# The reciprocal of the softmax sum goes to the partitions through device memory

### What is the reference?

```python
x = x + moe(x)                                   # 2 x 512 tokens, 128 channels, 8 experts, top 2, and a shared one
xn = layernorm(x, g_in)
q = (xn @ Wq) split in 16 heads of 64; k, v = halves of (xn @ Wkv)     # k and v shared by all heads
sim = q @ k.T * 64**-0.5 + bias[h]               # with one null key and value in front; causal, and masked keys
attn = softmax(sim)                              # over 513 columns
x = x + layernorm((attn @ v) joined over heads @ Wo, g_out)
```

### Which lines change?

For all steps but the last, SyncE writes the 1,024 reciprocals of a step to scratch in device memory, one float each, in the order head, token, and reads them back with one broadcast for each head into 64 partitions of `inv_wide`. The write stands in the SP queue ahead of the query copies of a step, the read-back behind them. VectorE's `normalise` waits for the read-back. The transpose, the selector matmuls and both ScalarE copies go, as do the split on GpSimd and the building of the selector. The last step keeps a path on TensorE: GpSimd repeats each reciprocal 64 times along the free axis, and four transposes put that into `X_BANK`.

```diff
         # SyncE
+            def inverse_out(p, b):
+                sp.wait_ge(inv_ok, ordinal(p, b) + 1)
+                if p > 0:
+                    sp.wait_ge(inv_in[b], 32 * p)
+                sp.dma_start(inv_dram[b].rearrange("h t p -> p (h t)"), inv_sum[:, b, :],
+                             allow_slow_non_contiguous=True).then_inc(inv_out[b], 16)
+
+            def inverse_in(p, b):
+                sp.wait_ge(inv_out[b], 16 * p + 16)
+                if p > 0:
+                    sp.wait_ge(head_ok, ordinal(p - 1, b) + 1)
+                for h in range(2):
+                    sp.dma_start(inv_wide[h * D:(h + 1) * D, b, :],
+                                 inv_dram[b, h:h + 1].rearrange("a t p -> a (t p)").broadcast_to([D, S])).then_inc(inv_in[b], 16)
...
             def body(p, par, j):
-                if p + 1 >= PAIRS:
-                    return
                 for b in range(B):
-                    copy_queries(p + 1, b)
+                    one = back(p, b, 1)
+                    by_dma = one and one != (PAIRS - 1, B - 1)
+                    if by_dma:
+                        inverse_out(*one)
+                    if p + 1 < PAIRS:
+                        copy_queries(p + 1, b)
+                    if by_dma:
+                        inverse_in(*one)
                 if p + 2 < PAIRS:
...
         # GpSimd
-                pool.tensor_copy(inv_split[:, b, 0:R], inv_sum[:, b, :]).then_inc(inv_hi_ok, 1)
-                pool.wait_ge(inv_hi_ok, n + 1)
-                pool.tensor_tensor(inv_split[:, b, R:2 * R], inv_sum[:, b, :], inv_split[:, b, 0:R].bitcast(f32),
-                                   ALU.subtract).then_inc(inv_split_ok, 1)
+                if (p, b) == (PAIRS - 1, B - 1):
+                    pool.tensor_copy(inv_rep[:].rearrange("p t (h d) -> p h t d", h=2),
+                                     inv_sum[:, b, :].rearrange("p (h t) -> p h t", h=2).unsqueeze(3).broadcast_to([P, 2, QT, D])).then_inc(inv_rep_ok, 1)
...
         # ScalarE
-                        if last and i == 4:
-                            act.wait_ge(invT_ps, ordinal(*last) + 1)
-                            nc.scalar.activation(inv_T[:, last[1], :], X_BANK[0:2 * R, 0:P], ACT.Copy).then_inc(invT_ok, 1)
-                        if two and i == 0:
-                            act.wait_ge(wide_ps, ordinal(*two) + 1)
+                        if two == (PAIRS - 1, B - 1) and i == 0:
+                            act.wait_ge(wide_ps, 1)
+                            act.wait_ge(head_ok, ordinal(*two) - 1)
                             nc.scalar.activation(inv_wide[:, two[1], :], X_BANK[:], ACT.Copy).then_inc(wide_ok, 1)
...
         # VectorE, normalise
-                dve.wait_ge(wide_ok, ordinal(p, b) + 1)
+                if (p, b) == (PAIRS - 1, B - 1):
+                    dve.wait_ge(wide_ok, 1)
+                else:
+                    dve.wait_ge(inv_in[b], 32 * p + 32)
...
         # TensorE
-                nc.tensor.transpose(X_BANK[0:2 * R, 0:P], inv_split[:, b, :].bitcast(f32), ident[:]).then_inc(invT_ps, 1)
...
                 for t in range(QT):
-                    last = mm(X_BANK[:, cols(t)], row_of_r[:, t, :], inv_T[:, b, :])
+                    last = nc.tensor.transpose(X_BANK[:, cols(t)], inv_rep[:, t, :], ident[:])
...
-                        if i == 3 and one and not drain:
-                            inverse_T(*one)
...
-                        if i == 4 and one and not drain:
-                            inverse_wide(*one)
```

More of the change, by code:

```diff
@@ L89, in moe_then_attention_program @@
         pick_r = sb("pick_r", [32 + E, EP, P], f32r)
-        row_of = sb("row_of", [2 * R, QT, P])
-        row_of_r = sb("row_of_r", [2 * R, QT, P], f32r)
         minus_half = sb("minus_half", [P, QT])
@@ L163, in moe_then_attention_program @@
         inv_sum = sb("inv_sum", [P, B, R])
-        inv_split = sb("inv_split", [P, B, 2 * R], f32r)
-        inv_T = sb("inv_T", [2 * R, B, P], f32r)
+        inv_rep = sb("inv_rep", [P, QT, 2 * D])
+        inv_dram = nc.dram_tensor("inv_dram", [B, 2, QT, P], f32, kind="Internal").ap()
         inv_wide = sb("inv_wide", [P, B, S])
@@ L182, in sems @@
             return [sem(x) if n is None else [sem(f"{x}_{i}") for i in range(n)] for x in names.split()]
-        const_step, ident_ok, earlier_ok, pick_ok, row_of_ok = sems("const_step ident_ok earlier_ok pick_ok row_of_ok")
+        const_step, ident_ok, earlier_ok, pick_ok = sems("const_step ident_ok earlier_ok pick_ok")
         leaky_ok, vw_step, wkv_split_ok, null_prod_ok = sems("leaky_ok vw_step wkv_split_ok null_prod_ok")
         wq_hi_ok, wq_split, rstd_ok, gap_ok, sum_ok = sems("wq_hi_ok wq_split rstd_ok gap_ok sum_ok")
-        inv_hi_ok, inv_split_ok, nullp_ok = sems("inv_hi_ok inv_split_ok nullp_ok")
+        inv_rep_ok, nullp_ok = sems("inv_rep_ok nullp_ok")
+        inv_out, inv_in = sems("inv_out inv_in", B)
         bias_ok, null_now_ok = sems("bias_ok null_now_ok", 2)
@@ L192, in moe_then_attention_program @@
         xnT_ps, k_ps, v_ps, nout_ps, fin_zero = sems("xnT_ps k_ps v_ps nout_ps fin_zero")
-        s_ps, t_ps, pv_ps, invT_ps, wide_ps, wo_ps, npT_ps, null_ps = sems("s_ps t_ps pv_ps invT_ps wide_ps wo_ps npT_ps null_ps")
+        s_ps, t_ps, pv_ps, wide_ps, wo_ps, npT_ps, null_ps = sems("s_ps t_ps pv_ps wide_ps wo_ps npT_ps null_ps")
         xT_a, expo_ok, wTh_ok, xnTh_ok, kh_ok = sems("xT_a expo_ok wTh_ok xnTh_ok kh_ok")
-        exp_ok, evac_a, nexp_ok, invT_ok, wide_ok, npT_ok = sems("exp_ok evac_a nexp_ok invT_ok wide_ok npT_ok")
+        exp_ok, evac_a, nexp_ok, wide_ok, npT_ok = sems("exp_ok evac_a nexp_ok wide_ok npT_ok")
         dve_step, warm_ok, zero_ok, xT_v, small_ok, logit_ok, weight_ok = sems("dve_step warm_ok zero_ok xT_v small_ok logit_ok weight_ok")
@@ L404, in _ @@
             split_wq(1, 1)
[L406 to L409, removed]
             causal(0, 0)
@@ L420, in _ @@
             rstd_of(4, slice(QT + QT // 2, U))
-            pool.tensor_copy(row_of_r[:], row_of[:]).then_inc(row_of_ok, 1)
             first_null(1)
@@ L1054, in weigh_values, with inverse_wide @@
                 last.then_inc(pv_ps, 1)
[L1056 to L1065, removed]
-                nc.tensor.transpose(X_BANK[0:2 * R, 0:P], inv_split[:, b, :].bitcast(f32), ident[:]).then_inc(invT_ps, 1)
[L1068 to L1072, removed]
+            def inverse_wide():
+                pe.wait_ge(inv_rep_ok, 1)
                 for t in range(QT):
-                    last = mm(X_BANK[:, cols(t)], row_of_r[:, t, :], inv_T[:, b, :])
+                    last = nc.tensor.transpose(X_BANK[:, cols(t)], inv_rep[:, t, :], ident[:])
                 last.then_inc(wide_ps, 1)
@@ L1145, in body @@
                         if drain and (b, i) == (0, 3):
-                            inverse_T(*one)
-                        if drain and (b, i) == (0, 4):
-                            inverse_wide(*one)
+                            inverse_wide()
                         if i >= 3 and one:
@@ L1154, in body @@
                             pe.wait_ge(wq_split, p + 1)
-                            if any_step(p, b, 2):
-                                pe.wait_ge(wide_ok, ordinal(p, b) - 1)
+                            if p > 0:
+                                pe.wait_ge(qlo_ok[1 - b], p + b)
+                            elif b == 1:
+                                pe.wait_ge(qlo_ok[0], 1)
                             else:
```

### Where does the old version spend its time?

The page is one execution under the profiler, slowest core; times in us unless marked ns, Lnnn a source line. Parts: engine busy times, 40 slices in busy tenths (PEclk is TensorE's granted clock), DMA queues, the critical chain, the costliest instruction groups (busy, mean ns, idle before and its releaser), DMA issues.

```text
span 224.8 us, 4379 instructions
## 1 busy us (share of the span) xinstructions
PE 211.0 (94%) x1366; PEld 155.7 (69%) x1366; DVE 158.2 (70%) x475; ACT 136.8 (61%) x391; POOL 53.6 (24%) x176
## 2 busy tenths in 40 slices
PE   6987999998799999999999999999999999999980
PEld 2664786977668577776868577776868577776750
DVE  5798989567877584867658584767657584865385
ACT  2724214227987686777777676867778686777320
POOL 6380145121401410141033014011501310110111
PEclk9979999999999999999999999999999999999995
DMA  5899000000628725960874496177628726000003
GB/s 146 214 223 359 16 0 0 3 0 1 141 57 181 226 54 130 239 150 6 186 231 97 88 239 158 30 165 221 133 48 196 225 48 133 10 1 3 0 0 93
DMA packets 22716, 25.04 MB, mean 111 GB/s; under 512 B 4765, under 2 KB 15142, under 8 KB 22694
## 3 DMA queue, kind: packets, MB, share of 16 engines
q1 hardware_dynamic: 22694, 24.77, 44.3%
HBM read 13.22 MB, written 0.52 MB: 61 GB/s over the span
## 4 chain that ended last, share of the span: by engine, by line
PE 82%; DVE 7%; ACT 4%; issue 3%; DMA 2%; POOL 1%; POOLq 0%; DVEq 0%
PE bank L853 63%; PE bank L1034 16%; ACT hidden L535 2%; DMA x_sb<-x_dram 2%; PE bank L1066 1%; DVE neg_s L773 1%; POOL rstd L376 1%; DVE hidden L624 1%; DVE score L631 1%; DVE weightT L654 1%; PE bank L873 0%; POOLq L59 0%; ACT q_both L510 0%; ACT q_one L512 0%; DVE stats L793 0%
## 5 line engine op out<-in xcount | busy, mean ns | idle before, releaser
L773 DVE CUSTOM_DVE_ANT_0 neg_s<-bank,bias_sb,neg_null_now 128x512 f32<-128x512 f32 (+3 forms) x128 | 65.9, 544 | 46.5 <-PE bank L853 46.3
L535 ACT ACTIVATE hidden<-neg_s,neg_max 128x512 f32<-128x512 f32 (+3 forms) x128 | 70.8, 555 | 29.0 <-DVE neg_max L773 29.0
L1034 PE MATMUL bank<-ident,hidden 128*128 128x128 f32 x320 | 48.8, 275 | 0.1
L853 PE MATMUL bank<-k_hi,q_both 128*128 128x512 f32 (+3 forms) x128 | 45.1, 357 | 1.3 <-DVE q_both L701 1.3
L853 PE MATMUL bank<-probsT,v_sb 128*64 128x512 f32 (+3 forms) x256 | 45.1, 452 | 0.0
L1034 PEld LDWEIGHTS bank<-ident,hidden 128*128 128x128 f32 x320 | 36.5, 141 | 2.8 <-issue 0.4
L853 PE MATMUL bank<-k_lo,q_one 65*128 65x512 f32 (+3 forms) x128 | 37.6, 324 | 0.0
L257 ACT ACTIVATE probsT<-bank 128x512 f32<-128x512 f32 x40 | 23.7, 593 | 17.1 <-PE bank L1034 17.0
L853 PEld LDWEIGHTS bank<-k_hi,q_both 128*128 128x128 f32 x128 | 24.3, 190 | 8.6 <-DVE neg_max L773 5.4
L259 DVE COPY probsT<-bank 128x512 f32<-128x512 f32 x40 | 27.4, 685 | 1.4 <-PE bank L1034 1.4
L853 PEld LDWEIGHTS bank<-k_lo,q_one 65*128 65x128 f32 x128 | 24.4, 190 | 0.7
(11 more groups left out here) (165 smaller groups left out, 290.1 us busy)
## 6 DMA issues: line engine op xcount, KB each, us to landing
bias_sb<-fside_16xSxS_dram SPq DMA_DIRECT2D x8, 512.0 KB, 5.5
q_both<-q_hi SPq DMA_DIRECT2D x28, 128.0 KB, 2.4
q_both<-q_lo SPq DMA_DIRECT2D x28, 128.0 KB, 2.4
q_one<-q_hi SPq DMA_DIRECT2D x28, 128.0 KB, 2.4
bias_sb<-fside_16xSxS_dram SPq DMA_DIRECT2D x8, 384.0 KB, 4.7
bias_sb<-fside_16xSxS_dram SPq DMA_DIRECT2D x8, 256.0 KB, 3.6
bias_sb<-fside_16xSxS_dram SPq DMA_DIRECT2D x8, 128.0 KB, 2.8
x_sb<-x_dram SPq DMA_DIRECT2D x1, 512.0 KB, 4.2
```

What stands on the lines that cost most here:

```text
L535: nc.scalar.activation(probs[:, b, h, at_t[t]:at_t[t] + w], neg_s[:, (b + i) % 2, off:off + w], ACT.Exp, bias=neg_max[:, b, h * QT + t:h * ...
L773: nc.vector.tensor_tensor_reduce(out=neg_s[:, (b + i) % 2, off:off + w], in0=S_BANK[(b + i) % 2][:, off:off + w], in1=bias_sb[:, par, h, a ...
L853: return nc.tensor.matmul(o, a, b, start=start, stop=stop, skip_group_check=loose)
L1034: last = nc.tensor.transpose(T_BANK[(b + i) % 2][:, cols(c)], probs[:, b, h, at:at + P], ident[:])
```

### What were the times without the change?

| what | value |
|---|---|
| time, median of 3 (range) | 228.77 us (228.44 to 229.86) |
| profiled execution: its time, its span | 226.55 us, 224.8 us |
| TensorE busy | 211.0 us, 94% of the span |
| VectorE busy | 158.2 us, 70% |
| ScalarE busy | 136.8 us, 61% |
| GpSimd busy | 53.6 us, 24% |
| DMA queue q1 | 22,694 packets, 24.77 MB, 44.3% of 16 engines |

### What happened to the run time?

New time over old: 1.386, so slower.

| what | before | after |
|---|---|---|
| median of 4 runs (range) | 229.25 us (228.44 to 229.86) | 317.80 us (315.53 to 319.33) |
| span of the profiled execution | 224.8 us | 317.2 us |
| TensorE busy | 211.0 us, 94% | 236.9 us, 75% |
| DMA queue q1 | 22,694 packets, 44.3% | 40,694 packets, 39.4% |

The change makes the kernel slower: the ratio is 1.386, 95% interval 1.376 to 1.396. The time is 62 us above the upper end of the range I gave.

The account below looks back on a forecast made before the run. TensorE was taken to set the pace at 10.10 us a step. An 11.0 us loop over thirteen steps adds 12 us, about 1 comes back, late landings add 3: 243 us, range 235 to 256.

Parts of the forecast that it names:

- 64 such floats: Single floats, in the SP queue shared with bias loads and copies: 3.1 us to land, so 3 us added for late landings.
- the loop: Query copies 3.67, second read-back 0.6, landing 2.4, normalisation 0.69, handover 0.1, projection to copies 3.56: 11.0 us for 10.10.
- TensorE's speed in it: Projection's start to the next query copies, within the loop: taken as 3.56 us from the profile before.
- the sum: Whole kernel: +12 us over thirteen steps, about 1 given back, 3 us for late landings; 243 us predicted.
- where I had 3.0: SP queue, second read-back: 0.6 us issue, then landing like a query copy, 2.4 us later.
- The selector's four matmuls: TensorE's attention steps: at most 0.66 us removed from each, but outside the loop.

### Why was the prediction wrong?

The direction was right, the size was not: I forecast 243 us, at most 256, and the kernel took 317.8 us against 229.25.

The main cause of the measured outcome is the write of 1,024 neighbouring single floats to device memory. Where a step waits for it, it lands 9 to 11 us after its issue; with nothing changed but its pieces, 128 runs of 32 bytes in place of single floats, the kernel took 268.9 us, which is 49 of the 89 us. It costs in two ways. Eight of the fifteen steps with a write wait for it outright, one of them 9.42 us in the chain of the result. In the others transfers issued after it come late: in most of them the issue of one query copy stalls for about 3 us. Put into the kernel before, where no step waits for it, the write still made 254.5 us of 228 (ratio 1.106); with 32-byte runs it made 228.0.

Point by point:

- The write of 1,024 single floats was put at "64 such floats took 3.1 us to land, so I add 3 us for late landings". This is the step that failed: a term of 3 us for what cost 49. (Two more terms were too small, the loop and TensorE's speed in it; they are the next two points.) Those 64 floats were read from device memory into SBUF at the start of the kernel, so the row says nothing of a write. On an empty core 1,024 neighbouring floats written singly take 8.9 to 10.2 us and the same floats read singly 2.3; written 32 bytes apart they take 2.7 to 3.0, so it is neither the count nor the direction alone, but several writes into the same 32 bytes of device memory. By the price of 3.1 us the write would also have landed before the copies behind it were out, so the sum had no term for the read-back's wait on it.
- The read-back stands behind six query copies, and copies, read-back, normalisation and projection were to close a loop of 11.0 us a step in place of 10.10. The loop is there: without any write the kernel took 270.3 us, and its chain goes through exactly these pieces. Its size was too small. With the write left out and TensorE held at full clock by matmuls of zeros, the kernel took 256.9 us. Its steps took 11.5 to 13.2 us, 12.2 on the mean of twelve: the read-back, from its issue to the normalisation, takes 3.6 to 3.8 us in the steps of 11.5 to 11.9 where I had 3.0, and in the longer steps a copy's issue is held up or the read-back lands later. So the loop holds about 28 us over the kernel before, where the sum had 12.
- From the start of the projection to the next copies the sum had 3.56 us, read from the kernel before. This took TensorE's speed as given. With the waits its granted clock fell to 0.78 to 0.89 on the mean of a step, where it was 1.00 before, and the eight projection matmuls behind a wait took 2.08 us in place of 1.05: the lower of the two levels, 1.2 GHz, in place of 2.4. The stretch became 4.7 to 6.0 us. Seven matmuls of zeros ahead of each wait brought the kernel without the write from 270.3 to 256.9 us, so the clock holds about 13 us there; sixteen in the kernel as changed brought 317.8 to 305.2. The Trainium skill says in "TensorE: Matmul & The Clock Gate", section "HAM oscillation — how this bites in real kernels", that a loop whose matmuls wait for a DMA at each turn can start every turn at the lower clock; the trace agrees, with 2.08 us for the same eight matmuls.
- The selector's four matmuls, at most 0.66 us a step, were said to lie outside this loop. They do. With 32-byte runs and the read-back put ahead of the copies, where the loop is broken, the kernel took 224.7 us, 1.8% under the one before. Even there only about 1.3 us of them show over twelve steps (119.9 us for 121.2), because in every second step, whose write follows the bias loads, VectorE waits up to 2.9 us for the read-back.

So the 89 us split into 49 for the single floats, 13 for the clock and 28 for the loop. That these add up is no proof, since each is the difference between one kernel and the next; the split belongs to this order of mending. The write also lengthens waits in which the clock falls, and the read-back moved alone, with the single floats kept, gave 328.3 us. That the direction came out right is no luck, for the loop is there; but the loop as I sized it gives 12 of the 89 us.

The net worth of the change without its faults is about nothing. Versions that compute the same values took 231.5 us (values turned on VectorE, four writes of 128-byte runs), 232.4 (the same with the bias loads moved) and 230.1 (16-byte runs and a strided read). In their traces the read-back or the query copies come late beside the bias loads, and the strided read costs VectorE 1.08 us for 0.69; how much each of these weighs was not separated. Only the version that leaves the values in another order was faster, and a way to keep that with the right order was not found. All transfers stood in the one queue of SyncE; whether a write issued by another engine would leave the copies alone was not tried.

### What carries over to other kernels?

Before a value goes to device memory, ask for the contiguous run at the destination: here, on an empty core, 4-byte runs side by side took 9 to 10 us and 32-byte runs 1.4, with the same bytes and the same count of issues. Price a write from a write, never from a read of the same pattern. Where a transfer gets into the loop of a step, add to it what stands ahead of it in its queue, what stands behind it, and matmuls at the lower clock after each wait.

### What was not expected of the hardware?

- Many 4-byte writes into the same 32 bytes of device memory seem to go one after another: eight to a stretch took 7 to 10 us, whether 16 or 128 such stretches were written; four runs of 8 bytes to a stretch took 3.2 us, two of 16 bytes 1.7 to 2.1, one of 32 bytes 1.4, and 1,024 floats 32 bytes apart 2.7 to 3.0. An estimate from these times is 0.3 to 1.3 us for each further write to a stretch, most where there are eight. That they are serialised is read from these times; no run shows the mechanism.
- The Trainium skill says in "DMA: Bandwidth & Descriptors", section "Specifications", that transfers under 512 bytes do a read-modify-write. No run here shows the read-modify-write itself. All pieces of the writes put into the kernel are shorter than that, and still runs of 32 bytes cost nothing that could be measured in it (228.0 us against 228.6): the fall in price came between 4 and 32 bytes.
- A slow write can hold up what is issued after it on the same queue. Behind the single floats a query copy's issue took up to 3.73 us in place of 0.6, where the longest in the kernel before is 1.13; with only the write added to the kernel before, a copy landed 10.68 us after its issue, where 2.4 is the median without it, and no semaphore stands between the two. In other steps copies were issued at 0.6 us each while the write was still out.
- Seven matmuls of zeros ahead of each wait held the granted clock at 1.00 on the mean of the stretch from 150 to 176 us, and paid for themselves: 256.9 us with them, 270.3 without, both with the write left out.
